# A fused norm, attention, expert and state space layer on one core: state products in consecutive steps, another placement rule, another beginning

### What does this kernel compute?

```python
xn = _layernorm(x)
# state space branch: a causal depthwise convolution of four taps, a linear
# recurrence with a 16x16 matrix, one gate, one output product
u = conv4(xn @ W_in + b_in) + conv_b
h = einsum('ij,bdj->bdi', tanh(A), h) + u_t[..., None] * Bp   # per time step
y = einsum('j,bdj->bd', Cp, h) + Dp[0] * u_t
out1 = silu(y) @ W_out + b_out
# attention, 16 heads of 16 features, no mask
attn = softmax(einsum('bqhd,bkhd->bhqk', q, k) / sqrt(16)) @ v
# experts: 8, the best two of a softmax gate, each 256x256
moe = einsum('bsef,bse->bsf', einsum('bsd,edf->bsef', xn, W_experts) + b_experts, combine)
x + out1 + (attn + moe)
```

### What does the change do?

`plan()` spreads Z's two units over two consecutive steps: the first is the last unit of step t, the second the first of t+1. A unit is placed if at least half of its cost (less 0.8 us where the step holds little else) is left of the step's share, and up to 1.0 us of unused share is carried on; before, a unit was placed while any share was left, and no unused share was carried on. Step -1 holds T and four new units D; V moves to step 0, Q 0 and 1 to step 1. D multiplies by `wqk0`, columns of wqk repeated so that the result has the rows of the stack of group 0; ScalarE and VectorE write it straight to `qst` and `kst`. The krylov chain gets a 17th row and column that carries a running sum; G is gone, and B multiplies fp32r stacks `bst` and `sst` of 68 rows. Splits of weights, loads and idle matmuls move to other steps and engines.

```diff
...
-COST = {"T": 0.45, "V": 0.75, "Q": 1.42, "Z": 2.05, "Y": 1.42, "C": 0.45, "M": 1.42, "O": 1.5, "G": 2.8, "B": 0.55,
+COST = {"T": 0.45, "V": 0.75, "Q": 1.42, "Z": 2.05, "Y": 1.42, "C": 0.45, "M": 1.42, "O": 1.5, "B": 0.25, "D": 1.42,
...
-WANTED.update({("C", 0): -12, ("G", 0): -10, ("B", 0): -10, ("B", 1): -10, ("B", 2): -10, ("B", 3): -10})
+WANTED.update({("C", 0): -12, ("B", 0): -10, ("B", 1): -10, ("B", 2): -10, ("B", 3): -10})
+FIRST = {-1: [("T", 0), ("T", 1), ("D", 0), ("D", 1), ("D", 2), ("D", 3)], 0: [("V", 0), ("V", 1), ("V", 2), ("V", 3)],
+         1: [("Q", 0), ("Q", 1)]}
...
-    at, xh, ln = {}, {0: -1}, {0: -1, 1: 2}
-    steps[-1] = [(k, 0, i) for k, i in (("T", 0), ("T", 1), ("Q", 0), ("Q", 1), ("V", 0), ("V", 1), ("V", 2), ("V", 3))]
-    for u in steps[-1]:
-        at[u] = -1
-    todo = [(k, b, i) for b in range(NB) for k, i in WANTED if b == 0 or k not in "GB"]
+    at, xh, ln = {}, {0: -1}, {0: -1, 1: 5}
+    for t, row in FIRST.items():
...
     todo = sorted((u for u in todo if u not in at), key=lambda u: 32 * u[1] + WANTED[u[0], u[2]])
     vector = [1.25 * (0 <= t < STEPS) for t in range(END + 40)]
...
             return max(after(("T", b, 1), 1), 32 * b - 18 if b > 1 else 0)
         if kind == "Q":
-            return max(after(("T", b, 1), 1), 32 * b - 10 if i < 2 else 32 * b + 6 if b else 1)
-        if kind == "G":
-            return 2
+            return max(after(("T", b, 1), 1), 32 * b - 10 if i < 2 else 32 * b + 6 if b else 7)
         if kind == "B":
-            return after(("G", 0, 0), 3)
...
+        spent = min(spent, 1.0) + max(left / max(last - t, 1), vector[t]) - fixed(t) - sum(COST[u[0]] for u in row)
+        for u in row:
+            load(*u, t)
         g, rest = divmod(t - 8, 8)
...
-        while spent > 0:
+        bare = fixed(t) < 1.5 and not any(COST[u[0]] > 0.5 for u in row)
+        while True:
             k = next((k for k, u in enumerate(todo) if soonest(*u) <= t), None)
-            if k is None:
+            if k is None or spent < COST[todo[k][0]] / 2 - 0.8 * bare:
                 break
+            bare = False
             u = todo.pop(k)
-            for u in [u, ("Z", u[1], 1)] if u[0] == "Z" else [u]:
-                row.append(u)
-                at[u] = t
-                spent -= COST[u[0]]
-                if u[0] != "Z" or u[2] == 0:
-                    load(*u, t)
+            row.append(u)
+            at[u] = t
+            spent -= COST[u[0]]
             if u[0] == "Z":
+                u = "Z", u[1], 1
                 todo.remove(u)
+                steps[t + 1].append(u)
+                at[u] = t + 1
+            else:
+                load(*u, t)
             if u[0] == "Y" and u[2] == 3:
                 xh[u[1] + 1] = max(ln[u[1] + 1] + 5, t + 1)
                 ln[u[1] + 2] = max(32 * u[1] + 64 - 29, xh[u[1] + 1] + 1)
...
+KRYLOV = {("T", 1): (2, 3), ("D", 0): (4,), ("D", 1): (5,), ("D", 2): (6,), ("D", 3): (7,)}
...
+                e.wait_ge(*full("D", 0, 3))
...
+        def step_rows(e, p, s):
+            src = kp[32:33, :]
+            e.dma_start(sraw[p:p + 4, :],
+                        bass.AP(src.tensor, src.offset + 253, [[src.ap[0][0], 1], [1, 4], [1, 512]])).then_inc(s, 16)
...
+                                          for f in range(2)])
+                elif u.kind == "D":
+                    if i == 0:
+                        e.wait_ge(*freed("T", 0, 1))
+                        e.wait_ge(s_lo[W_Q0], 1)
+                    ws = slice(128 * i, 128 * i + 128)
+                    ins = three(P[:, :], [((wq0h[:, f, ws], wq0l[:, f, ws]), (xTh[0][:, f, :], xTl[0][:, f, :]))
...
-                    e.wait_ge(s_rr[1], 64)
-                    e.wait_ge(s_pc, 2)
-                    for c, (lo, n, r) in enumerate(((0, 512, 128), (128, 384, 128), (256, 256, 128), (384, 128, 128))):
-                        ins = e.matmul(P[0:1, lo:lo + n], onesf, Rraw[:, r:r + n], start=(c == 0), stop=(c == 3))
                 elif u.kind == "B":
                     if i == 0:
-                        e.wait_ge(s_srs, 80)
-                        e.wait_ge(s_bw, 1)
-                    ins = e.matmul(P[:, :], bwr[:, 128 * i:128 * i + 128], srs, start=True, stop=True)
+                        e.wait_ge(s_sl, 2)
+                    ins = e.matmul(P[:, :], bst[:, 128 * i:128 * i + 128], sst[0:68, :], start=True, stop=True)
                 ins.then_inc(s_full[u.bank], 1)
             def krylov(s):
                 P = TB[:, s % 2, :]
                 m = 1 << s
-                pw, pt = Pm[:, s % 2, 0:16], Pm[:, s % 2, 16:32]
+                pw, pt = Pm[:, s % 2, 0:17], Pm[:, s % 2, 17:34]
...
                     e.wait_ge(s_kv, 2 * s)
-                ins = e.matmul(P[0:16, 0:m], pt, V0[:, 0:m], start=True, stop=True)
+                ins = e.matmul(P[0:17, 0:m], pt, V0[:, 0:m], start=True, stop=True)
                 if s < 8:
-                    e.matmul(P[0:16, 256:272], pt, pw, start=True, stop=True)
-                    ins = e.matmul(P[0:16, 272:288], pw, pt, start=True, stop=True)
+                    e.matmul(P[0:17, 256:273], pt, pw, start=True, stop=True)
+                    ins = e.matmul(P[0:17, 273:290], pw, pt, start=True, stop=True)
                 ins.then_inc(s_kx, 1)
...
                 if t:
                     e.wait_ge(s_mx, t)
-                if t % 8 == 0:
+                if t in (0, 1):
+                    e.wait_ge(*freed("D", 0, 2 * t + 1))
+                elif t % 8 == 0:
                     e.wait_ge(*stacked(g))
...
             e.wait_ge(s_init, 1)
-            idle_turns(10)
+            idle_turns(16)
             for s in range(2):
...
-                            idle_turns(4)
+                            idle_turns(3 * (u.kind == "T"))
+                    if t == 0 and (u.kind, u.i) == ("V", 0):
+                        krylov(8)
+                    if t == 0 and (u.kind, u.i) == ("V", 1):
+                        e.wait_ge(s_kv, 17)
+                        e.wait_ge(s_ct, 4)
+                        e.matmul(TB[:, 1, :], ct, V0[:, :], start=True, stop=True).then_inc(s_kr, 1)
+                if 0 <= t < 8 and not AT[t]:
+                    idle_turns(4)
         @block.scalar
         def _(e):
...
                     m = 2 * w + half
                     e.activation(qkh[:, w, :], P[:, :], ACT.Identity, bias=bq[:, m:m + 1]).then_inc(s_qkh, 1)
+                elif u.kind == "D":
+                    jj, w = divmod(i, 2)
+                    if i == 0:
+                        e.wait_ge(s_c[C_BQ0], 16)
+                    if w == 0:
+                        e.activation(qst[:, 0, jj, :], P[:, :], ACT.Identity, bias=bq0[:, jj:jj + 1]).then_inc(s_dh, 2)
+                    else:
+                        e.wait_ge(s_pad, 2)
+                        for h in range(2):
+                            r = slice(64 * h, 64 * h + 48)
+                            e.activation(kst[r, 0, jj, :], P[r, :], ACT.Identity,
+                                         bias=bq0[r, 2 + jj:3 + jj]).then_inc(s_dh, 1)
                 elif u.kind == "Z":
                     e.wait_ge(*full("Z", b, 0))
...
                     split(W_E0)
+                elif t == 1:
+                    e.wait_ge(s_bw, 2)
+                    e.copy(bst, bwr).then_inc(s_wh, 1)
+                    split(W_E1)
                 elif t == 2:
                     e.wait_ge(s_rr[0], 64)
                     e.wait_ge(s_rr[1], 64)
                     e.copy(Rh[:, :], Rraw).then_inc(s_Rh, 1)
-                elif t == 1:
-                    split(W_E1)
+                    e.wait_ge(s_srs, 48)
+                    e.copy(sst[0:68, :], sraw).then_inc(s_sh, 1)
+                elif t == 3:
+                    split(W_IN)
                 elif t == 4:
-                    split(W_IN)
...
                     e.copy(bhi, braw).then_inc(s_bh, 1)
-                elif t == 6:
+                elif t == 12:
                     split(W_OUT)
-            for i in (C_A, C_AT, C_BP):
+            for i in (C_A, C_AT):
                 e.dma_start(*small[i]).then_inc(s_c[i], 16)
-            e.dma_start(stages[W_QK][0], kp_rows(wqk)).then_inc(s_w[W_QK], 16)
...
+                e.activation(Pm[0:16, 0, 17 * k:17 * k + 16], am[:, k, :], ACT.Tanh).then_inc(s_pm0, 1)
             for s in range(2):
                 krylov(s)
-            split(W_QK)
+            split(W_Q0)
             for t in range(-1, END + 1):
                 for u in early(t):
                     unit(u)
+                    for s in KRYLOV.get((u.kind, u.i), ()) if t == 0 else ():
+                        krylov(s)
                 T = t - LAG
                 if 0 <= T < STEPS:
                     e.wait_ge(s_ST, T + 1)
                     if T >= NP:
                         e.wait_ge(s_PV, (T - NP) // 2 + 1)
...
                             split(W_VG)
-                        for s in KRYLOV.get((u.kind, u.i), ()):
-                            krylov(s)
```

(144 more changed lines are left out.)

88 lines of the change are left out of this document (45 added, 43 removed).

### What did one profiled run look like?

How to read it: one execution, slowest core, us unless ns; L and a number is a source line. 1 busy time by engine, 2 the same in 40 slices (tenths; PEclk the granted TensorE clock), 3 DMA queues, 4 the chain that set the end, 5 groups by cost and what they waited for, 6 DMA issues and landing times.

```text
span 822.6 us, 13136 instructions
## 1 busy us (share of the span) xinstructions
PE 780.8 (95%) x4368; PEld 450.7 (55%) x4368; DVE 584.4 (71%) x834; ACT 530.3 (64%) x916; POOL 390.7 (47%) x531
## 2 busy tenths in 40 slices
PE   8799999999999999999999999999999999989996
PEld 7456555555555645565555554566455554544553
DVE  4687876977588766986679766796659866579730
ACT  4446676676666656675676756767566765757765
POOL 6544644564355624563446713456235532424544
PEclk9789999999999999999999999999899998999999
DMA  9401111031110311102111221103111120202100
GB/s 276 88 2 41 40 36 34 11 91 40 40 41 3 90 39 39 40 21 72 40 40 40 53 74 38 38 11 91 38 41 40 41 60 22 50 18 69 34 2 26
DMA packets 32497, 39.30 MB, mean 48 GB/s; under 512 B 8639, under 2 KB 18661, under 8 KB 32430
## 3 DMA queue, kind: packets, MB, share of 16 engines
q1 hardware_dynamic: 31102, 36.71, 17.0%
q0 software_dynamic: 512, 0.95, 0.7%
q10 hardware_dynamic: 816, 0.80, 0.3%
HBM read 8.18 MB, written 4.19 MB: 15 GB/s over the span
## 4 chain that ended last, share of the span: by engine, by line
PE 74%; DVE 17%; issue 4%; DMA 1%; ACT 1%; SPq 1%; POOL 0%; POOLq 0%; DVEq 0%; ACTq 0%
PE PS L426 39%; PE SB L552 12%; DVE mx L981 10%; PE PS L584 10%; PE TB L568 5%; PE PS L476 3%; DVE ys L837 3%; PE PS L442 2%; DVE xl L869 1%; DMA kst<-qkl 1%; PE PS L510 1%; ACT Pt L771 1%; PE PS L524 1%; PE PS L438 1%; PE PS L489 1%
## 5 line engine op out<-in xcount | busy, mean ns | idle before, releaser
L981 DVE TENSOR_REDUCE mx<-SB 128x2 f32<-128x1024 f32 x256 | 313.1, 1223 | 179.5 <-PE SB L552 178.6
L1035 POOL TENSOR_TENSOR acc<-acc,mt 128x256 f32<-128x256 f32 x320 | 249.4, 786 | 249.2 <-ACT mt L632 180.0
L771 ACT ACTIVATE Pt<-TB 128x1024 f32<-128x1024 f32 x251 | 257.6, 1026 | 40.0 <-PE TB L568 36.7
L632 ACT ACTIVATE mt<-PS,cpad 128x256 f32<-128x256 f32 x256 | 107.7, 471 | 88.4 <-PE PS L426 86.4
L552 PE MATMUL SB<-kst,qst 48*128 48x512 f32 x512 | 130.3, 506 | 21.7 <-DVE mx L981 17.2
L584 PE MATMUL PS<-Pt,V 128*17 128x512 f32 x1024 | 137.1, 608 | 1.1 <-ACT Pt L771 1.1
L552 PEld LDWEIGHTS SB<-kst,qst 48*128 48x128 f32 x512 | 48.4, 186 | 128.7 <-DVE mx L981 67.7
L426 PE MATMUL PS<-weh,xTh 128*128 128x512 f32 x256 | 110.5, 432 | 1.8 <-DVE xTl L850 1.0
L568 PE MATMUL TB<-qst,kst 50*128 50x512 f32 x502 | 103.4, 407 | 2.5 <-ACT Pt L771 1.2
L426 PE MATMUL PS<-wel,xTh 128*128 128x512 f32 x256 | 101.1, 395 | 0.0
L426 PE MATMUL PS<-weh,xTl 128*128 128x512 f32 x256 | 100.7, 393 | 0.0
(11 more groups left out here) (148 smaller groups left out, 1162.1 us busy)
## 6 DMA issues: line engine op xcount, KB each, us to landing
qst<-qkh SPq DMA_DIRECT2D x124, 64.0 KB, 2.2
kst<-qkh SPq DMA_DIRECT2D x124, 64.0 KB, 2.2
out<-acc SPq DMA_DIRECT2D x8, 512.0 KB, 3.0
qst<-qkl SPq DMA_DIRECT2D x62, 64.0 KB, 2.2
kst<-qkl SPq DMA_DIRECT2D x62, 64.0 KB, 2.2
acc<-in_x SPq DMA_DIRECT2D x7, 512.0 KB, 3.9
Bt<-in_wexp SPq DMA_DIRECT2D x2, 512.0 KB, 7.2
raw<-in_wexp SPq DMA_DIRECT2D x2, 512.0 KB, 9.7
```

The source lines that it names most:

```text
L632: return e.activation(mt[:, item % NM, :], P, ACT.Copy, scale=scale)
L771: e.activation(Pt[:, T % NP, :, :], turned_bank(T)[:, :, :], ACT.Exp, scale=0.25).then_inc(s_ex, 1)
L981: e.tensor_reduce(mx[:, g % 2, 0:2, 4 * jj + a], SB[:, :, :], AX.X, ALU.max).then_inc(s_mx, 1)
L1035: e.tensor_tensor(v, v, mt[:, item % NM, :], ALU.add).then_inc(s_mt, 1)
```

### What were the times without the change?

| what | value |
| --- | --- |
| time before, median of 3 runs (range) | 823.03 us (821.91 to 824.93) |
| the profiled execution's own time, its span | 824.43 us, 822.6 us |
| TensorE busy (PE) | 780.8 us, 95% |
| VectorE busy (DVE) | 584.4 us, 71% |
| ScalarE busy (ACT) | 530.3 us, 64% |
| GpSimd busy (POOL) | 390.7 us, 47% |
| mean granted TensorE clock | 0.975 |
| chain that ended last: PE, DVE, issue | 74%, 17%, 4% |

### What happened to the run time?

The edit saved 1.6% of the run time.

| | before | after |
| --- | --- | --- |
| time, median of 4 runs (range) | 823.42 us (821.91 to 824.93) | 810.74 us (809.57 to 812.29) |
| ratio, 95% interval | | 0.9841 (0.981 to 0.9872) |
| span of the profiled execution | 822.6 us | 807.7 us |
| TensorE busy; without work | 780.8; 41.8 us | 771.6; 36.1 us |
| mean granted TensorE clock in it | 0.975 | 0.993 |

The account below looks back on a forecast made before the run. The prediction took TensorE to bound the kernel, busy 781 of 823 us. From 823 it took 4 us of idle time and 2 us of clock at the beginning and 4 us in the middle: 813 us, 804 to 822 in 8 cases of 10.

Parts of the forecast that it names:

- A smoother placement: 4 us: Steady middle: smoother placement touches part of TensorE's 17.2 us of waits for VectorE's maxima; 4 us won.
- Score 0 near 18.5 us: Beginning: four D products feed the first scores directly, V and Q move behind; score 0 starts 6 us sooner.
- TensorE's work stays even within 1 us: Whole kernel: D adds 5.6 us, G's 2.3 us fall away, B takes 4 to 5 us less; even within 1 us.
- 4 us less idle time and 2 us of clock at the beginning: Beginning: shorter stack wait and VectorE queue win 4 us; TensorE kept fed from 24.2 to 60 us regains 2 us.
- The way to the other side: Early scores meet more ScalarE and VectorE work, rule gives nothing: 5 us lost, 828 us; slower by over 0.5%: chance 0.11.

### Why the time came out as forecast, and which terms did not

The forecast was 813 us, the measured time 810.74 us against 823.42 us. The total was near; its terms were not, and that their errors made up for each other was luck. The forecast took 6 us from the new beginning and 4 us from the placement; measured, the placement gave all of the gain and the beginning nothing on top of it.

The main cause of the gain is the placement of TensorE's units in the steady steps: Z's two products in consecutive steps, and the rule that places a unit only when at least about half of its cost is left of the step's share. With the old beginning and only the new placement the kernel took 810.48 us, the whole gain, 13.1 us against 823.57 us beside it.

**"A smoother placement: 4 us."** The forecast said that two Z products in one step hold the next score back and leave VectorE with a pile of work. That was right in direction and mechanism, and the size was 2.2 to 3.3 times too small: the placement measured 13.1 us on the old beginning and 8.9 us on the new one (819.64 to 810.74 us). The forecast took a part of the 17.2 us that TensorE waited for maxima and stopped there. It missed two things. First, the placement rule counts by itself. On the new beginning, with both Z products still in one step, the new rule alone brought 3.7 us (819.64 to 815.95), and parting Z on top of it 5.2 us. In the profiles the rule won 8.1 us between the scores of steps 13 and 255 and lost 7.5 us before the score of step 13, of which one V product more is about 0.75 us by `COST`. Parting Z under the old rule and the old beginning brought only 3.1 us; in that profile other products waited 6.2 us, instead of 0.8, for banks that VectorE had not read. Second, it counted TensorE's clock only at the beginning. In the profile before, behind four of the seven later pairs of Z the granted clock fell to 1.2 GHz for 3.4 to 6.8 us after a stand of TensorE of 1.1 to 1.6 us; in the kernel after it did so nowhere from 80 us to the tail. The Trainium skill, page "Perfetto Trace Analysis", section "Matmul Optimizations", says that the matmul engine scales its power with its utilization, so that matmuls should run back to back. The trace agrees, with 0.50 of granted clock from 582 to 586 us behind a stand of 1.58 us, though not behind every such stand: one of 1.49 us near 485 us had no fall behind it.

How much of the gain is clock is not settled. Over 34 runs of the kernel before, time fell by 5.5 us for each 0.01 of mean granted clock, with clocks from 0.968 to 0.984; the median rose from 0.979 to 0.991, which by that slope is 6.6 us, about half. That is an estimate from a correlation. The two profiles say the same: of the 17.1 us between the scores of steps 13 and 255, TensorE's busy time for the same units is 8.8 us and its time without work 8.3 us. For the placement alone the clock's part is smaller. On the old beginning the new placement took 812.99 us in its one execution at a mean clock of 0.982, and the kernel before took 820.96 to 823.06 us in its seven executions at 0.982: about 8 of the 13.1 us, or more, stay at equal clock. With six stands behind Z filled by idle matmuls the kernel before took 822.19 us, ratio 0.9986 (0.9959 to 1.0013); but the mean clock's median rose to 0.984 only, and the fillers cost time themselves, so what the clock alone is worth stays open.

**"Score 0 near 18.5 us."** The first score was forecast 6 us sooner, as four D products would feed it directly. It came at 21.0 us, 3.3 us sooner. T, the transposes, started at 10.3 instead of 8.8 us, behind 16 idle matmuls (6.7 us) and two steps of the krylov chain, and four D took 1.6 us each for 1.4. No run prices this delay by itself.

**"TensorE's work stays even within 1 us."** It held, as far as the rows show: the bias products B went from 5.9 to 1.6 us as forecast, the 2.3 us of the response sum G are gone, four D came with 6.5 us, so the work is even within 0.1 us. (The forecast's own terms, 5.6 us for D against 2.3 us and 4 to 5 us, add up to 0.7 to 1.7 us less.)

**"4 us less idle time and 2 us of clock at the beginning."** The new beginning was to win 6 us. The idle time is where this step failed. With the new beginning alone the kernel took 819.64 us, 3.9 us less, instead of 6; and in its profile only 1.3 us of that, with one V product fewer done, lie before the score of step 13. In the changed kernel even that was given back: on the new placement the beginning is worth nothing (810.48 us without it, 810.74 us with it). From 24.2 to 60 us TensorE stood 7.65 us instead of 5.75. The clock there rose from 0.76 to 0.90, as hoped. The greatest single loss lies at 66 us: the plan puts the four V products of sequence 1 (its values) right behind its T (its transposes), and TensorE stands 3.6 us until VectorE has made the low parts of their input, with the clock at half from about 69 to 73 us. It came with the new rule in the first steps: with the old rule on the new beginning two M products (experts) lay between T and V, and the longest wait there was 1.03 us. Swapping the rows of steps 11 and 12 brought 804.63 us, 6.1 us less than the changed kernel, nearly all of it (5.4 us in the profiles) before the score of step 13.

**The way to the other side** (the first scores meet more work of ScalarE and VectorE, TensorE stands, and the rule gives nothing: 5 us lost) was half there: TensorE did stand, and the score of step 13 came 3.0 us later than before. But the rule did not give nothing, and the steady steps outweighed the loss.

### What carries over to other kernels?

Where a static schedule runs one engine at 95%, judge a placement by what it does to the engine that answers: two long units in one step left VectorE idle (4.1 us here) and made it the bottleneck in the steps behind, where TensorE stood and in four places of seven its clock fell. Put one hand-over between the long units, but do not expect that alone to do it (3.1 us here), as the rule for all other units counts as much; and put other work between a producer and the product that needs its last result: two swapped rows were worth 6.1 us here, half as much as the whole change. And time the parts of such a change in both orders: here each of the two, beginning and placement, was worth more alone (3.9 and 13.1 us) than on top of the other (nothing and 8.9 us).

### What did the runs show of the hardware?

A stand of TensorE of only 1.1 to 1.6 us, in steps that were otherwise nearly full, was followed by the half clock in four places, and in other places not: in the same execution one of 1.49 us (485 us) had no fall behind it, in the kernel after one of 1.09 us had none, and with Z parted under the old rule three of 1.78 and 1.79 us had none. So the length of the stand does not tell by itself. The outcome differs between executions of one kernel: the mean granted clock of the kernel before lay between 0.968 and 0.984 in 34 runs, the time between 819.6 and 829.4 us.

An idle matmul of 128x128 in fp32 took 0.25 us in a steady step (nine in 2.27 us), so nine filled more than the stand of 1.58 us that they were meant for; the sixteen at the start of the changed kernel took 0.42 us each (6.69 us).
